# A graph network's last stage: three of 25 node tiles by dense count matrices in place of gathers

## The chip, the cores and the metric

The kernel runs on one core of a Trainium2 chip. The core's engines are named as in the profile: TensorE (PE, its weight loads PEld), VectorE (DVE), ScalarE (ACT), GpSimd (POOL) and SyncE (SP). The metric is the time of one execution on the device in microseconds.

## What is computed

3125 nodes of 128 features and 103125 edges, sorted by destination, each with one of 16 relations and a weight. The kernel computes two graph layers; the change is in the second, whose inputs are the normed node features `h`:

```python
msg = x[src]
seg = dst * r + edge_type
agg = segment_sum(msg, seg, n * r)
cnt = segment_sum(ones, seg, n * r)
agg = (agg / maximum(cnt, 1)[:, None]).reshape(n, r, d)
x_rgcn = einsum('nrd,rdo->no', agg, W) + x @ root + bias
agg_t = segment_sum(msg * w[:, None], dst, n)
x_time = agg_t / clip(deg, 1)[:, None]
xc = x_rgcn + x_time @ tp_w + tp_b
h = relu(xc)
return (h - mean) * rsqrt(var + eps) * gamma + beta
```

## The kernel before

The nodes stand in 25 tiles (NT) of 128. All stages before the last one prepare the edges and compute the first layer; the change touches them only in a few operations that set up columns. `h` is split into three bf16 parts that add up to the f32 value: `H3` holds them in SBUF, and a copy lies in DRAM (`table3`), one row of 384 values for each node.

The last stage goes tile by tile; a tile is a block. The edges of a block lie in chunks of 128. A full block has 34 chunks (BLC), the last block 15. Chunk n only reaches the 16 nodes from RANGE[n] on. Of these each engine does the following.

- POOL (`gather_block`, L562) issues one indirect DMA for each chunk: it brings the source rows of 128 edges into one of 34 slots of `ring`. It may refill a slot when PE has used it (`s_used`) and when ACT has copied the next block's indices (`s_idx`).
- DVE builds the one-hots of five chunks at a time (`onehots(b, u)`, L1019, u = 0 to 6, in three buffers): relation and node (`oh_seg`, 256 columns), node times the edge's weight in three bf16 parts (`oh_tim`, 48 columns), node and relation (`oh_rel`, `oh_typ`). It may build group u when PE has used group u - 2.
- PE (`chunk`, L1617) multiplies each of the chunk's three bf16 parts by `oh_seg` into bank 0 or 1 (a bank holds 32 nodes of 16 relations: a window) and by `oh_tim` into bank 2, and the counts into bank 2 with a matmul of 16 columns.
- ACT copies each finished window from its bank into `aggn` (L1330), and at the end of a block the time sums, the counts and the block's `h` (L1338 to L1340). PE clears the banks with matmuls by zero (L1624 at a block's start, L1628 at a window's).
- PE does the product of block b - 1 (`block_product`, L1648) in block b, after chunk 4: root, time and 16 relation weights in f32, into banks 3 to 7.
- DVE makes the result of block b - 1 from it (`result`, L1041: 16 dependent operations for the relations, then the norm, for which ACT takes a square root, `root_of`, L1317) and `store` hands it to SP. In the program of DVE this stands between `onehots(b, 2)` and `onehots(b, 3)`.

Each engine runs its own list in order; semaphores tie them together. The loop `onehots_block` (L1088), the loop `block` on ACT (L1321) and `block` on PE (L1666) give the order.

Of the kernel before, what the change touches and what calls it, by code (L numbers as in the profile page):

```python
# [16 lines left out]
P = 128  # L17
# [20 lines left out]
def gnn_kernel(nc, x, src, dst, etype, eweight, eweight1, W1, b1, W2, b2, basis, comp, root, bias, tp_w, tp_b,  # L38
# [54 lines left out]
    QD = P // 4  # L93
    QLAST = [max(n for n in range(BLC) if RANGE[n] // QD <= q) for q in range(4)]
    QFIRST = [min(n for n in range(BLC) if (RANGE[n] + RD - 1) // QD >= q) for q in range(4)]
    assert all(QFIRST[q] > QLAST[q - 2] for q in (2, 3)) and QLAST[3] == BLC - 1
    IXEND = [QLAST[0] + 1, QLAST[1] + 1, QLAST[2] + 1, BLC]
    RING = BLC

# [31 lines left out]
    with ExitStack() as ctx:  # L131
# [8 lines left out]
        H = sb("H", [P, NT, F])  # L140
        aggT = sb("aggT", [P, NPAD])
# [3 lines left out]
        ew1C = sb("ew1C", [P, NW])  # L145

# [14 lines left out]
        iota_h = sb("iota_h", [P, RC], I16)  # L161
# [33 lines left out]
        def carve(shape, dt=F32, reset=False):  # L195
# [38 lines left out]
        key_i, lo_i, ok_i = (carve([P, WT, P], I32) for _ in range(3))  # L234
        assert at[0] <= rows_end
        keyW, loW, okW = (v.bitcast(F32) for v in (key_i, lo_i, ok_i))
# [15 lines left out]
        oh_seg = carve([P, 3, RJ, RC], BF16)  # L252
        oh_tim = carve([P, 3, 3 * RD * RJ], BF16)
# [6 lines left out]
        aggn = carve([P, R, P])  # L260
        cntT = carve([R, P])
        inv = carve([P, 2, R])
        timeT = carve([P, 3, P])
        h2Tt = carve([P, P])
        fin = carve([P, 5, F])
        outt = carve([P, F])
# [25 lines left out]
        oh_half = oh_words.bitcast(BF16)  # L292
        oh_lo_b = oh_half[:, 0:2 * HB * P].rearrange("p (a g j c) -> p a g j c", a=2, j=P, c=2)
# [5 lines left out]
        w_eq = sb("w_eq", [P, 2, WC * BW], BF16).rearrange("p a (g j c) -> p a g j c", j=WC, c=2)  # L299
# [55 lines left out]
            sem(n) for n in ("g_trn", "g_rel", "g_blk", "g_chain", "g_var", "g_rt", "g_res", "g_store"))  # L355
        block = ctx.enter_context(nc.Block())
# [30 lines left out]
        def _(sp):  # L387
# [41 lines left out]
            with sp.If(fast == 1):  # L429
# [16 lines left out]
                with sp.Fori(0, NT - 1) as b:  # L446
                    sp.wait_ge(s_res, b + 1)
                    sp.dma_start(out[ds(b * P, P), :], outt).then_inc(s_out, 16)
                sp.wait_ge(s_res, NT)
                sp.dma_start(out[(NT - 1) * P:N, :], outt[0:NLAST, :]).then_inc(s_out, 16)  # L450
                sp.wait_ge(s_out, 16 + 16 * NT)
            with sp.Else():
# [3 lines left out]
                sp.wait_ge(s_cols16, 1)  # L456
# [27 lines left out]
        def _(pool):  # L484
# [16 lines left out]
            g.partition_all_reduce(tw[0:EP, 2:4], tw[0:EP, 0:2], EP, RMAX).then_inc(s_twred, 1)  # L501
# [10 lines left out]
            g.partition_all_reduce(tw[0:EP, 8:9], tw[0:EP, 7:8], EP, RADD).then_inc(s_twred2, 1)  # L512
# [18 lines left out]
            with pool.If(fast == 1):  # L531
# [30 lines left out]
                def gather_block(b, chunks):  # L562
                    for n in range(chunks):
                        if n == 0 or n in IXEND:
                            pool.wait_ge(s_idx, b * 4 + (sum(n >= e for e in IXEND) + 1))
                            pool.sem_inc(s_gate, 1)
# [7 lines left out]
                with pool.Fori(0, NT - 1) as b:  # L574
                    gather_block(b, BLC)
                gather_block(NT - 1, LASTC)
            with pool.Else():
# [4 lines left out]
                pool.wait_ge(s_cols16, 1)  # L582
# [19 lines left out]
        def _(dve):  # L602
# [16 lines left out]
            v.memset(matched, 0.0)  # L619
            v.memset(ix16, 0)  # L620
# [87 lines left out]
            ch.step(v.tensor_tensor(tw[0:EP, 4:5], tw[0:EP, 2:3], tw[0:EP, 3:4], ALU.add))  # L708
            ch.here()
            ch.step(v.tensor_scalar(tw[0:EP, 4:5], tw[0:EP, 4:5], TINY, None, ALU.add))  # L710
            ch.here()
            ch.step(v.reciprocal(tw[0:EP, 4:5], tw[0:EP, 4:5]))
            ch.here()
            ch.step(v.tensor_scalar(tw[0:EP, 5:6], tw[0:EP, 4:5], DECAY, None, ALU.mult))
            ch.here()
            v.scalar_tensor_tensor(tw[0:EP, 6:7], tw[0:EP, 5:6], -1.0, tw[0:EP, 2:3], ALU.mult,
# [29 lines left out]
            v.tensor_copy(iota_h, iota_i)  # L746
# [23 lines left out]
            ch.step(v.scalar_tensor_tensor(keyW, key_i, 1.0, okW, ALU.add, ALU.mult))  # L770
            v.tensor_reduce(matched[:, 0:1], okW.rearrange("p t c -> p (t c)"), AX_X, ALU.add)
# [30 lines left out]
            ch.step(v.scalar_tensor_tensor(seg16, rel16, float(R), tyf16, ALU.mult, ALU.add))  # L802
# [9 lines left out]
            ch.step(v.tensor_scalar(tw[0:EP, 9:10], tw[0:EP, 8:9], TINY, None, ALU.add))  # L812
            ch.here()
            ch.step(v.reciprocal(tw[0:EP, 10:11], tw[0:EP, 9:10]))
            ch.here()
            dve.wait_ge(s_wexp, 2)
# [182 lines left out]
            with dve.If(fast == 1):  # L999

                dve.wait_ge(s_table, 16 * 5)
                v.tensor_copy(iota_t.rearrange("p (d j) -> p d j", j=RJ),
                              iota_f[:, 0:RD].unsqueeze(2).to_broadcast([P, RD, RJ])).then_inc(s_wparts, 1)
                dve.wait_ge(s_wparts, 2)

# [13 lines left out]
                def onehots(b, u):  # L1019
# [6 lines left out]
                    def view(words):  # L1026
                        return words.rearrange("p (d j) -> p d j", j=RJ)[:, :, 0:cn]

                    for oh, f in ((oh_typ, 3), (oh_rel, 1)):
                        last = v.tensor_tensor(view(oh[:, to, :]), view(iota_t),  # L1030
                                               now[:, n:n + cn, f].unsqueeze(1).to_broadcast([P, RD, cn]), ALU.is_equal)
                    last.then_inc(s_rel, 1)
                    for j in range(cn):
                        v.tensor_scalar(oh_seg[:, to, j, :], iota_h, now[:, n + j, 0:1], None, ALU.is_equal)  # L1034
# [693 lines left out]
```

## Time and profile before

| | us |
|---|---|
| median of 3 runs | 1900.83 (1897.72 to 1902.15) |
| the profiled execution | 1905.75 |
| span of the profiled execution | 1903.7 |
| mean granted clock of PE in it | 0.843 of 2.4 GHz |

The profile shows one execution, in microseconds from the start of its span. "Busy" is the time in which an engine had an instruction in work. An instruction's own time is longer than the step from one to the next where they overlap, so steps are read from the starts. The granted clock is 1.0 at 2.4 GHz and 0.5 at 1.2 GHz.

### The profile page before, as it was taken

What the parts mean: (1) busy time and instruction counts of PE and PEld (TensorE: products, weight loads), DVE (VectorE), ACT (ScalarE), POOL (GpSimd) and SP (SyncE); (2) the same over time, 40 slices, a digit from 0 to 9 for tenths busy, and PEclk for the clock granted to TensorE, in tenths of its full rate; (3) what the DMA queues carried; (4) which work ended last, traced back from release to release, by engine and by line L of the source; (5) the groups of instructions that cost most, each with busy time, mean ns of one, the idle gap of its engine ahead of it and who ended that gap; (6) DMA issues with size and microseconds to landing.
All of it is one profiled execution on the core that took longest, in us unless ns stands there. A gap on an engine that the chain in (4) does not pass through costs nothing.

```text
span 1903.7 us, 42935 instructions
## 1 busy us (share of the span) xinstructions
PE 1502.9 (79%) x16187; PEld 1113.9 (59%) x16187; DVE 1170.6 (61%) x3773; ACT 360.7 (19%) x830; POOL 1123.2 (59%) x1087
## 2 busy tenths in 40 slices
PE   3746998995888899668777888778887888878886
PEld 3633665554866677436555666556665666656654
DVE  7989995205898888534554555555555455554554
ACT  7164555000222222310010000000001000000000
POOL 1500000782777774057777777777777777777772
PEclk9977999997599999767888888887788788887887
DMA  4302200311111111023222222332222222222221
GB/s 118 99 1 95 123 2 15 152 65 50 48 47 48 47 49 28 27 82 81 79 78 79 80 78 80 80 80 80 79 79 78 80 78 80 80 79 80 80 78 35
DMA packets 65418, 133.03 MB, mean 70 GB/s; under 512 B 19891, under 2 KB 45478, under 8 KB 64055
## 3 DMA queue, kind: packets, MB, share of 16 engines
q0 software_dynamic: 47280, 99.19, 19.4%
q1 hardware_dynamic: 18052, 32.56, 4.9%
q8 instruction: 70, 1.15, 0.2%
q14 instruction: 16, 0.13, 0.0%
HBM read 114.44 MB, written 17.24 MB: 69 GB/s over the span
## 4 chain that ended last, share of the span: by engine, by line
PE 32%; POOL 24%; DVE 17%; issue 15%; DMA 8%; ACT 2%; DVEq 1%; POOLq 0%; SPq 0%; ACTq 0%
POOL arena L570 17%; PE bank L1640 9%; POOL H L549 7%; PE bank L1472 6%; DMA arena<-table_scratch,arena 6%; DVE oh_words L846 4%; DVE arena L1055 3%; PE bank L1660 3%; PE bank L1643 2%; PE bank L1645 2%; PE bank L1449 2%; PE bank L1476 2%; DMA H<-table_scratch,H 1%; DVE arena L698 1%; PE bank L1489 1%
## 5 line engine op out<-in xcount | busy, mean ns | idle before, releaser
L570 POOL DMA_INDIRECT arena<-table_scratch,arena x831 | 798.6, 961 | 335.0 <-issue 232.0
L1640 PE MATMUL bank<-arena 128*128 128x256 bf16 (+15 forms) x3369 | 589.7, 282 | 58.7 <-DMA arena<-table_scratch,arena 58.4
L1643 PE MATMUL bank<-arena 128*128 128x48 bf16 x2493 | 506.5, 225 | 0.0
L1640 PEld LDWEIGHTS bank<-arena 128*128 128x128 bf16 x3369 | 313.3, 110 | 141.0 <-DMA arena<-table_scratch,arena 68.2
L1030 DVE TENSOR_TENSOR arena<-arena 128x80 bf16<-128x80 bf16 (+1 forms) x342 | 86.6, 294 | 385.2 <-PE bank L1645 381.9
L1643 PEld LDWEIGHTS bank<-arena 128*128 128x128 bf16 x2493 | 278.2, 112 | 1.3
L549 POOL DMA_INDIRECT H<-table_scratch,H x196 | 211.8, 1081 | 64.9 <-issue 54.0
L1472 PE MATMUL bank<-arena,H 128*128 128x400 bf16 x1200 | 229.4, 337 | 3.0 <-DVE H L383 3.0
L1330 ACT COPY arena<-bank 128x512 f32<-128x512 f32 x98 | 59.0, 602 | 879.3 <-PE bank L1645 879.3
L1034 DVE TENSOR_SCALAR arena<-iota_h,arena 128x256 bf16<-128x256 int16 x831 | 181.5, 295 | 0.0
L1645 PE MATMUL bank<-arena 128*16 128x16 bf16 x831 | 157.1, 189 | 0.0
L1645 PEld LDWEIGHTS bank<-arena 128*16 128x16 bf16 x831 | 79.6, 96 | 130.5 <-issue 104.3
L522 POOL TENSOR_TENSOR Wr<-oh_words,compb 128x2048 f32<-128x2048 f32 x1 | 3.6, 3642 | 257.4 <-DVE H L383 257.4
L1472 PEld LDWEIGHTS bank<-arena,H 128*128 128x128 bf16 x1200 | 108.5, 98 | 72.5 <-issue 7.4
L1055 DVE SCALAR_TENSOR_TENSOR arena<-bank,arena 128x128 f32<-128x128 f32 x400 | 140.9, 352 | 14.2
L1628 PE MATMUL bank<-clear,zerob 128*128 128x512 bf16 x98 | 47.6, 485 | 112.4 <-DVE arena L1037 112.4
L1449 PE MATMUL bank<-oh_words 128*128 128x50 bf16 x3600 | 125.3, 193 | 11.4 <-DVE oh_words L860 11.3
L1449 PEld LDWEIGHTS bank<-oh_words 128*128 128x128 bf16 x3600 | 124.6, 105 | 15.3 <-DVE oh_words L860 12.3
L860 DVE TENSOR_TENSOR oh_words<-w_eq,H 128x500 bf16<-128x500 bf16 x360 | 128.6, 412 | 0.0
L846 DVE TENSOR_TENSOR oh_words<-iota,loB 128x2560 bf16<-128x2560 bf16 x80 | 119.0, 1487 | 9.6 <-PE bank L1445 7.9
L1236 ACT COPY arena<-bank 128x500 f32<-128x500 f32 x120 | 69.1, 576 | 259.6 <-PE bank L1449 255.3
L1549 PEld LDWEIGHTS bank<-H 128*128 128x128 f32 x400 | 70.9, 223 | 72.9 <-DMA H<-table_scratch,H 42.9
(248 smaller groups left out, 1877.1 us busy)
## 6 DMA issues: line engine op xcount, KB each, us to landing
arena<-table_scratch,arena POOLq DMA_INDIRECT x831
spill_scratch<-arena SPq DMA_DIRECT2D x4, 2500.0 KB, 7.8
arena<-spill_scratch SPq DMA_DIRECT2D x4, 2500.0 KB, 9.6
H<-table_scratch,H POOLq DMA_INDIRECT x196
table_scratch<-H SPq DMA_DIRECT2D x5, 480.0 KB, 2.9
table_scratch<-H SPq DMA_DIRECT2D x1, 1600.0 KB, 7.1
out_dram<-arena SPq DMA_DIRECT2D x24, 64.0 KB
edge_scratch<-arena SPq DMA_DIRECT2D x1, 1160.2 KB
```

What stands on the lines that cost most here:

```text
L549: g.indirect_dma_start(v_ring[:, n, :], None, table_dram, bass.IndirectOffsetOnAxis(ap=v_ix[:, half * VRING + n:half * VRING + n + 1], axi ...
L570: g.indirect_dma_start(ring[:, n, :], None, table3, bass.IndirectOffsetOnAxis(ap=idxs[:, n:n + 1], axis=0)).then_inc(landed[n // RJ], 16)
L846: v.tensor_tensor(oh_lo_b[:, half], iotas(P, HB // 2, 0, P), pairs(loB[:, ds(c0, HB)], P), ALU.is_equal)
L860: last = v.tensor_tensor(w_dh[:, k % 2, part], w_eq[:, k % 2], pairs(w_part[:, part, ds(c0, BW)], WC), ALU.mult)
L1030: last = v.tensor_tensor(view(oh[:, to, :]), view(iota_t), now[:, n:n + cn, f].unsqueeze(1).to_broadcast([P, RD, cn]), ALU.is_equal)
L1034: v.tensor_scalar(oh_seg[:, to, j, :], iota_h, now[:, n + j, 0:1], None, ALU.is_equal)
L1055: v.scalar_tensor_tensor(fin[:, r % 2, :], bank[4 + r // 4][:, (r % 4) * F:(r % 4 + 1) * F], inv[:, 1, r:r + 1], fin[:, (r + 1) % 2, :], A ...
L1449: mm = t_.matmul(to, w_lo[:, i % 2, w // 2, :, w % 2], w_dh[:, i % 2, part, w // 2, :, w % 2], start=(part == 0), stop=(part == 2))
L1472: mm = t_.matmul(to, H3[:, hi, k * F:(k + 1) * F], block, start=(hi == 0 and k == 0), stop=(hi == NT - 1 and k == 2))
L1640: t_.matmul(bank[q % 2][:, (a0 - q * QD) * R:(a1 - q * QD) * R], row, seg[:, (a0 - d0) * R:(a1 - d0) * R], start=False, stop=False, skip_g ...
L1643: t_.matmul(bank[2][:, 0:3 * P].rearrange("p (k d) -> p k d", d=P)[:, :, d0:d0 + RD], row, tim, start=False, stop=False, skip_group_check= ...
L1645: t_.matmul(bank[2][0:R, 3 * P + d0:3 * P + d0 + RD], typ, rel, start=False, stop=False, skip_group_check=True).then_inc(s_used, 1)
```

## The change

The last three tiles (22 to 24, 309 nodes) are no longer gathered. Their sums are made from `H3`, which lies in SBUF, by dense count matrices. For 16 nodes at a time, in each of blocks 1 to 20, eight windows of two nodes are built: a one-hot of the edges' source within its tile (`d_lo`) is multiplied by a one-hot of source tile, node and relation (`d_key`, 800 columns), by the weights (`d_tim`, three times 50 columns) and by the node (`d_rel`). ACT copies these counts into `S`, DVE splits the weighted ones into three bf16 parts (`dense_times`), and PE multiplies `H3` by `S`, 25 source tiles by three parts, 304 columns each, into bank 2. The five operations of `dense_group` make the one-hots of all 16 nodes except `d_key`, which has one operation for each window. The sums of the three tiles are gathered in `aggD` and `cntD`, and their products and results follow in the last block.

So blocks 0 to 21 remain, all of 34 chunks. In the last of them (21) the products of tiles 22, 23 and 24 stand after chunks 14, 20 and 26, and their results between the one-hots. Tile 21 comes last.

In addition the chunks change: relation and time one-hots now lie in one tile of 19 x 16 columns (`oh_all`), a part of a chunk is one matmul of 304 columns, and the windows in banks 0 and 1 are 26 nodes wide, five to a block instead of four. The three time one-hots of a group become one operation. `root_of` comes after the second window's copy instead of the first's. In the early stages DVE, PE and ACT make the keys and weights of the dense nodes (some three operations of 256 columns, four transposes and two copies, one exponential), and `iota_h` is made 1024 long in four operations.

```diff
+    RK3 = R + 3
+    QD = 26
+    QN = -(-P // QD)
...
+    DT = 3
+    GT = NT - DT
+    DN = 16
+    DW = DN // WD
+    DG = GT - 2
...
+    KD = NT * WD * R
+    KA = 13 * WD * R
+    BUILD, APPLY = 14, 24
...
-                with pool.Fori(0, NT - 1) as b:
-                    gather_block(b, BLC)
-                gather_block(NT - 1, LASTC)
+                with pool.Fori(0, GT) as b:
+                    gather_block(b)
...
+                def dense_group(b):
+
+                    dve.wait_ge(s_dbu, b * DW + 2)
+                    here, half = ds(b * DW + (D0 - DW), DW), DW // 2
+                    v.tensor_tensor(d_eq, iotas(P, half, 1, WC), pairs(keyB[:, here], WC), ALU.is_equal).then_inc(s_deq, 1)
+                    v.tensor_tensor(d_lo, iotas(P, half, 0, P), pairs(loB[:, here], P), ALU.is_equal)
+                    here = ds(b * DW - DW, DW)
+                    v.tensor_tensor(d_typ, iotas(P, half, 0, R), pairs(d_cols[:, 0, here], R), ALU.is_equal)
+                    v.tensor_tensor(d_rel, iotas(P, half, 0, WD), pairs(d_cols[:, 1, here], WD), ALU.is_equal)
...
+                    v.tensor_tensor(d_tim, d_eq.unsqueeze(2).to_broadcast(shape),
+                                    d_part[:, ds(b * half - half, half)].unsqueeze(3).to_broadcast(shape), ALU.mult)
+
+                def dense_onehots(b, w):
+
+                    dve.wait_ge(s_dbu, b * DW + (w + 1))
+                    v.tensor_scalar(d_key[:, w % 2, :], iota_h[:, 0:KD], d_keys[:, ds(b * DW + (w - DW), 1)], None,
+                                    ALU.is_equal).then_inc(s_doh, 1)
+
...
+                def dense_times(b):
+
+                    dve.wait_ge(s_dev, b * DW + (DW + 2))
+                    for k in range(3):
+                        to = S[:, :, (R + k) * DN:(R + k + 1) * DN]
...
-                    for k in range(3):
-                        last = v.tensor_tensor(view(oh_tim[:, to, k * RD * RJ:(k + 1) * RD * RJ]), view(oh_rel[:, to, :]),
-                                               wpart[:, k, n:n + cn].unsqueeze(1).to_broadcast([P, RD, cn]), ALU.mult)
-                    last.then_inc(s_ohr, 1)
...
+                    v.tensor_tensor(oh_all[:, to, 0:cn, RC:].rearrange("p j (k d) -> p k j d", k=3),
+                                    view(oh_rel[:, to, :]).unsqueeze(1).to_broadcast([P, 3, cn, RD]),
+                                    wpart[:, :, n:n + cn].unsqueeze(3).to_broadcast([P, 3, cn, RD]),
+                                    ALU.mult).then_inc(s_ohr, 1)
...
+                with dve.Fori(1, DG + 1) as b:
                     block_columns(b)
-                    for u in range(-(-chunks // RJ)):
+                    for u in range(3):
                         onehots(b, u)
-                        if u == 2:
-                            result(b - 1)
-                            store(b - 1)
-
-                with dve.Fori(1, NT - 1) as b:
-                    onehots_block(b, BLC)
-                onehots_block(NT - 1, LASTC)
-                result(NT - 1)
-                store(NT - 1)
+                    dense_group(b)
+                    result(b - 1, b - 1)
+                    store(b - 1, b - 1)
+                    for u, windows in ((3, (0, 1)), (4, (2, 3, 4, 5, 6)), (5, (7,))):
+                        onehots(b, u)
+                        for w in windows:
+                            dense_onehots(b, w)
+                    dense_times(b)
+                    onehots(b, 6)
+                block_columns(GT - 1)
+                for u in range(len(BUF)):
+                    onehots(GT - 1, u)
+                    if u > 1 and u - 2 <= DT:
+                        tile = GT - 2 if u == 2 else GT + u - 3
+                        result(GT - 4 + u, tile)
+                        store(GT - 4 + u, tile)
+                result(NT - 1, GT - 1)
+                store(NT - 1, GT - 1)
...
+                def dense_window(b, w):
+
+                    act.wait_ge(s_dbu, b * DW + (w + 3))
+                    if w == 0:
+                        act.wait_ge(s_dap, b)
+                    low, high = bank[4 + 2 * (w % 2)], bank[5 + 2 * (w % 2)]
+                    seg = S[:, :, w * WD * R:(w + 1) * WD * R]
+                    sn = KA // (WD * R)
+                    for s0, s1, of, cols in ((0, sn, low, KA), (sn, NT, high, KD - KA)):
+                        a.copy(seg[:, s0:s1], of[:, 0:cols].rearrange("p (s c) -> p s c", c=WD * R))
+                    a.copy(St[:, :, w * WD:(w + 1) * WD],
+                           low[:, KA:KA + WC].rearrange("p (s d) -> p s d", d=WD)).then_inc(s_dev, 1)
+
+                def dense_sums(b):
+
+                    act.wait_ge(s_dap, b + 1)
+                    a.copy(cntD[:, ds(b * DN - DN, DN)], bank[2][0:R, DK + P:DK + P + DN])
+                    a.copy(aggD[:, 0:R, ds(b * DN - DN, DN)], bank[2][:, 0:R * DN].rearrange("p (d r) -> p r d", r=R))
+                    a.copy(aggD[:, R:RK3, ds(b * DN - DN, DN)],
+                           bank[2][:, R * DN:DK].rearrange("p (k d) -> p k d", d=DN)).then_inc(s_dac, 1)
...
+                        if q == 1:
                             root_of(b - 1)
-                    a.copy(timeT.rearrange("p k d -> p (k d)"), bank[2][:, 0:3 * P])
-                    a.copy(cntT, bank[2][0:R, 3 * P:4 * P]).then_inc(s_timd, 1)
-                    a.copy(h2Tt, h2T[:, ds(b * P, P)]).then_inc(s_timd, 1)
-
-                block(0, True, BLC)
-                with act.Fori(1, NT - 1) as b:
-                    block(b, False, BLC)
-                block(NT - 1, False, LASTC)
+                            for w in range(DW if more else 0):
+                                dense_window(b, w)
+                        if q and q <= DT and not more:
+                            root_of(GT - 2 + q)
+                    if more:
+                        dense_sums(b)
+                    ends(b)
...
-                                t_.matmul(bank[q % 2][:, (a0 - q * QD) * R:(a1 - q * QD) * R], row,
-                                          seg[:, (a0 - d0) * R:(a1 - d0) * R], start=False, stop=False,
-                                          skip_group_check=True)
-                        t_.matmul(bank[2][:, 0:3 * P].rearrange("p (k d) -> p k d", d=P)[:, :, d0:d0 + RD], row, tim,
-                                  start=False, stop=False, skip_group_check=True)
-                    t_.matmul(bank[2][0:R, 3 * P + d0:3 * P + d0 + RD], typ, rel, start=False, stop=False,
+                                t_.matmul(bank[q % 2][:, 0:RK3 * QD].rearrange("p (k d) -> p k d", d=QD)[
+                                    :, :, a0 - q * QD:a1 - q * QD], row, moving[:, :, a0 - d0:a1 - d0],
+                                    start=False, stop=False, skip_group_check=True)
...
+                def dense_build(b, w):
+
+                    pe.wait_ge(s_doh, b * DW + (w + 1))
+                    pe.wait_ge(s_dev, b * DW + (w + 1))
+                    if w == 0:
+                        pe.wait_ge(s_fin, b * FS + (R + 2))
+                    h = w % 2
+                    low, high, lo = bank[4 + 2 * h], bank[5 + 2 * h], d_lo[:, w // 2, :, h]
+                    t_.matmul(low[:, 0:KA], lo, d_key[:, h, 0:KA], start=True, stop=True, skip_group_check=True)
+                    t_.matmul(high[:, 0:KD - KA], lo, d_key[:, h, KA:KD], start=True, stop=True, skip_group_check=True)
+                    for k in range(3):
+                        t_.matmul(low[:, KA:KA + WC], lo, d_tim[:, w // 2, k, :, h], start=(k == 0), stop=(k == 2),
+                                  skip_group_check=True)
+                    t_.matmul(bank[2][0:R, DK + P + w * WD:DK + P + (w + 1) * WD], d_typ[:, w // 2, :, h], d_rel[:, w // 2, :, h],
+                              start=False, stop=False, skip_group_check=True).then_inc(s_dbu, 1)
+
+                def dense_apply(b, tiles):
+
+                    for t in tiles:
+                        if t == 0:
+                            pe.wait_ge(s_dtm, b)
+                        for k in range(3):
+                            mm = t_.matmul(bank[2][:, 0:DK], H3[:, t, k * F:(k + 1) * F], S[:, t, :], start=False,
+                                           stop=False, skip_group_check=True)
+                        if t == NT - 1:
+                            mm.then_inc(s_dap, 1)
...
+                with pe.Fori(1, DG + 1) as b:
+                    for n in range(BLC):
                         chunk(b, n, False)
                         if n == RJ - 1:
-                            block_product(b - 1, BLC)
-
+                            block_product(b - 1, b - 1)
+                        if 0 <= n - BUILD < DW:
+                            dense_build(b, n - BUILD)
+                        if n >= APPLY:
+                            dense_apply(b, range(NT * (n - APPLY) // (BLC - APPLY), NT * (n - APPLY + 1) // (BLC - APPLY)))
                 for n in range(BLC):
-                    chunk(0, n, True)
-                with pe.Fori(1, NT - 1) as b:
-                    block(b, BLC)
-                block(NT - 1, LASTC)
-                block_product(NT - 1, LASTC)
+                    chunk(GT - 1, n, False)
+                    if n == RJ - 1:
+                        block_product(GT - 2, GT - 2)
+                    if n in (14, 20, 26):
+                        dense_product(GT - 1 + (n - 14) // 6, (n - 14) // 6)
+                block_product(NT - 1, GT - 1)
```

## Rows read from the trace of the kernel before

**Rows 1.** The page: the busy time of the engines over the span.

```profile
PE 1502.9 (79%) x16187; PEld 1113.9 (59%) x16187; DVE 1170.6 (61%) x3773; ACT 360.7 (19%) x830; POOL 1123.2 (59%) x1087
```

**Rows 2.** The page, a group: busy, mean ns | idle before, releaser.

```profile
L570 POOL DMA_INDIRECT arena<-table_scratch,arena x831 | 798.6, 961 | 335.0 <-issue 232.0 <-ACT arena L1315 82.0 <-PE bank L1645 21.0
```

**Rows 3.** Windows: busy us and instructions of each engine, PE clock, DMA, GB/s.

```profile
1000.00:1200.00 200.00, 161.49 (x1484) 119.49 (x1483) 104.88 (x476) 15.65 (x51) 151.87 (x158) 0.80 0.30 79
```

**Rows 4.** Waits, 900 to 1800: who waited for whom, us, times, longest.

```profile
POOL arena L570 <- issue: 198.7, 652, 0.3
PEld bank L1640 <- DMA arena<-table_scratch,arena: 53.1, 41, 1.9
```

**Rows 5.** Timeline, PE, first and last blocks: start, us, what; SP's last store.

```profile
870.27 0.39 PE L1624 MATMUL bank<-clear,zerob 128*128 128x512 bf16 x1 [1.50 <-ACT arena L1340]
...
1860.69 0.59 PE L1624 MATMUL bank<-clear,zerob 128*128 128x512 bf16 x1 [1.59 <-ACT arena L1340]
...
1882.47 0.77 PE L1655 MATMUL bank<-roots,arena 128*128 128x128 f32 x2 [2.34 <-ACT arena L1330]
...
1890.01 0.39 PE L1662 MATMUL bank<-ident,arena 16*128 16x16 f32 x2
...
1900.50 0.30 SPq L450 DMA_DIRECT2D out_dram<-arena  x1
```

**Rows 6.** Timeline, PE, one block; brackets: idle before it and its releaser.

```profile
1001.40 0.39 PE L1640 MATMUL bank<-arena 128*128 128x256 bf16 x1 [1.17 <-DMA arena<-table_scratch,arena]
...
1006.38 0.80 PE L1655 MATMUL bank<-roots,arena 128*128 128x128 f32 x2
...
1011.77 0.39 PE L1662 MATMUL bank<-ident,arena 16*128 16x16 f32 x2
...
1018.13 0.28 PE L1640 MATMUL bank<-arena 128*128 128x256 bf16 x1
...
1018.85 0.28 PE L1640 MATMUL bank<-arena 128*128 128x256 bf16 x1
...
1024.60 0.61 PE L1628 MATMUL bank<-clear,zerob 128*128 128x512 bf16 x1 [4.97 <-DVE arena L1037]
...
1040.59 0.19 PE L1645 MATMUL bank<-arena 128*16 128x16 bf16 x1
...
1042.28 0.61 PE L1624 MATMUL bank<-clear,zerob 128*128 128x512 bf16 x1 [1.50 <-ACT arena L1340]
...
1135.29 0.49 PE L1655 MATMUL bank<-roots,arena 128*128 128x128 f32 x2
...
1139.95 0.39 PE L1662 MATMUL bank<-ident,arena 16*128 16x16 f32 x2
```

**Rows 7.** Timeline, DVE, same block: the result's first operation.

```profile
1012.31 0.35 DVE L1048 SCALAR_TENSOR_TENSOR arena<-bank,invdeg,biasb 128x128 f32<-128x128 f32 x1 [3.98 <-PE bank L1662]
```

**Rows 8.** Instructions like the new ones: two of PE's timeline, then groups.

```profile
419.72 4.56 PE L1472 MATMUL bank<-arena,H 128*128 128x400 bf16 x26
...
476.27 1.41 PE L1449 MATMUL bank<-oh_words 128*128 128x50 bf16 x30
...
L1034 DVE TENSOR_SCALAR arena<-iota_h,arena x831: 267/280/505, 820.9 to 1868.6; 128x256 bf16<-128x256 int16 x167
...
L1236 ACT COPY arena<-bank x120: 576/576/579, 460.8 to 772.6; 128x500 f32<-128x500 f32 x120
...
L846 DVE TENSOR_TENSOR oh_words<-iota,loB 128x2560 bf16<-128x2560 bf16 x80 | 119.0, 1487 | 9.6 <-PE bank L1445 7.9 <-PEq L366 1.7
L847 DVE TENSOR_TENSOR oh_words<-iota,keyB 128x1000 bf16<-128x1000 bf16 x80 | 53.8, 672 | 0.0
...
L381 DVE CAST H<-aggT 128x640 bf16<-128x640 f32 x5 | 4.1, 820 | 0.2
```

**Rows 9.** Timeline, ACT, same block: the square root of the result.

```profile
1020.68 0.20 ACT L1319 ACTIVATE rowsc<-rowsc 128x1 f32<-128x1 f32 x1 [3.91 <-DVE rowsc L1066]
```

**Rows 10.** Windows, columns as in rows 3: four us after the stall.

```profile
1024.00:1028.00 4.00, 3.40 (x31) 2.62 (x31) 2.23 (x14) 0.00 (x0) 3.09 (x4) 0.50 0.27 74
```

More of the change, by code:

```diff
@@ L445, in _ @@
                 sp.sem_inc(s_out, 16)
-                with sp.Fori(0, NT - 1) as b:
+                with sp.Fori(0, GT - 1) as b:
                     sp.wait_ge(s_res, b + 1)
                     sp.dma_start(out[ds(b * P, P), :], outt).then_inc(s_out, 16)
-                sp.wait_ge(s_res, NT)
-                sp.dma_start(out[(NT - 1) * P:N, :], outt[0:NLAST, :]).then_inc(s_out, 16)
+                for n, tile in enumerate((*range(GT, NT), GT - 1)):
+                    sp.wait_ge(s_res, GT + n)
+                    rows = min(P, N - tile * P)
+                    sp.dma_start(out[tile * P:tile * P + rows, :], outt[0:rows, :]).then_inc(s_out, 16)
                 sp.wait_ge(s_out, 16 + 16 * NT)
@@ L560, in _, with gather_block @@
                 pool.wait_ge(s_table, 16 * 5)
[L562 to L563 removed]
+                def gather_block(b):
+                    for n in range(BLC):
                         if n == 0 or n in IXEND:
[L565 removed]
+                            pool.wait_ge(s_idx, b * QN + (sum(n >= e for e in IXEND) + 1))
                             pool.sem_inc(s_gate, 1)
@@ L1346, in _ @@
+                for q in range(QN):
+                    window(0, q, True)
+                ends(0)
+                with act.Fori(1, DG + 1) as b:
+                    block(b, True)
+                block(GT - 1, False)
                 root_of(NT - 1)
@@ L1661, in block_product @@
                                   start=True, stop=True, skip_group_check=True)
-                    mm = t_.matmul(mixed[:, 2 * F:2 * F + R], cntT, ident[0:R, 0:R], start=True, stop=True,
+                    mm = t_.matmul(mixed[0:m, 2 * F:2 * F + R], counts[:, rows], ident[0:R, 0:R], start=True, stop=True,
                                    skip_group_check=True)
                     mm.then_inc(s_blk, 1)
-                def block(b, chunks):
-                    for n in range(chunks):
+                def block_product(seq, b):
+                    pe.wait_ge(s_wind, b * QN + (QN + 2))
+                    pe.wait_ge(s_timd, b * 2 + 2)
+                    products(seq, aggn, cntT, h2Tt, slice(0, P))
```

233 lines of the change are left out of this document (163 added, 70 removed).

## Prediction

> **What bounds the kernel now.** I read the engines first, then the last stage's instruction groups and waits, then one block on each engine in order of time. No engine stands out in the shares: PE 79%, POOL 59%, DVE 61% [rows 1]. The last stage runs from the first gather to the end, over half the span, and consists of 831 gathers on POOL [rows 2]. There POOL starts a gather every 1.266 us (158 in 200 us, of which 0.96 is the instruction and 0.3 its issue), and its only long entry among the waits is that issue [rows 3, 4]. So POOL never waits for another engine: 34 gathers are 43.0 us, and from block 1's clear (870.27) to block 24's (1860.69) there are 23 periods of 43.06 us [rows 5]. POOL sets the pace, as the change supposes.
>
> The question is how far behind the next bound lies. PE is in order, and a block is a chain on it [rows 6]. It takes chunks 0 to 4 in 4.98 us, from 1001.40, when the gathers have landed, to 1006.38: 0.99 us each, at the low clock. Then comes the product of the block before, 1006.38 to 1012.16, 5.8 us. DVE can only now begin that block's result [rows 7]: its first operation starts at 1012.31, and it must also finish `onehots(b, 3)`, queued behind the result, before PE may take chunk 15. PE has done chunks 5 to 14 by 1019.6 and sits idle 4.97 us, until 1024.60, 12.3 us after the result began. Chunks 15 to 33 last until 1040.78, then it waits 1.50 us for ACT, which takes the last window and the counts, and clears at 1042.28. In this chain PE waited for gathers 41 times, 53 us, in some 21 blocks [rows 4], 2.5 us a block. So PE's own chain is about 43.06 - 2.5 = 40.6 us. The second bound is only 6% below the first.
>
> **The change part by part.** *Gathers.* 22 blocks of 34 = 748 instead of 831: 83 x 1.266 = 105 us less on POOL, if POOL stays the bound.
>
> *Chunks.* The relation and time matmuls of a part become one of 304 columns. At the high clock a chunk takes 0.72 us now (1018.13 to 1018.85) [rows 6]. The 26 matmuls of 400 columns took 4.56 us with the last one's 0.33 in it, so 0.169 each [rows 8]; 304 columns are then 0.129, and the three parts fall from some 0.163 to 0.129 each, or stay where a window's edge splits them (15 of the 34 chunks). I take 0.64 a chunk, bounds 0.62 and 0.72. At the low clock nothing is gained: the columns, 304, are the same.
>
> *Dense building.* Eight windows in each of blocks 1 to 20, each of matmuls of 416, 384, three of 50 and one of 2 columns: 0.176 + 0.163 + 3 x 0.042 (30 of these in 1.41 us, the last one's 0.19 in it) + 0.06 = 0.52 us at the high clock [rows 8], 0.95 at the low one. In the program they come after chunk 14 to chunk 21. The first needs `dense_onehots(b, 0)`, which DVE issues behind the result and `onehots(b, 3)`. So not one of them fills the idle 4.97 us; the first one-hot lengthens it. That one-hot is 800 int16 values: 256 took 0.28 [rows 8], so between that and 3 x 0.28; I take 0.5.
>
> *Dense application.* 25 tiles x 3 parts x 0.129 = 9.7 us a block, after chunks 24 to 33, also behind the wait. Here the Trainium skill speaks otherwise ("TensorE: Matmul & The Clock Gate", section "Back-to-back issue gap"): it gives about 81 ns at 128 columns and 131 at 512 for a sustained stream of weight loads and matmuls; an estimate between them for 304 is 104 ns, 7.8 us a block, and by it the total would be 38 us lower. The rows of this kernel, 0.169 at 400 columns, disagree with it, and I go by them.
>
> *Evacuation and splitting.* ACT copies 850 columns a window; 500 take 0.58 now [rows 8], so about 1.0, less than the 1.16 in which PE does a chunk and a window: hidden, except the last. After the eighth window stand that 1.0, two handovers (0.2) and `dense_times`, five f32 operations over 400 values. 640 took 0.82 [rows 8], so about 0.57 each, 2.9 with handovers (bounds 1.8 and 4). PE covers 4.1 with chunks 22 to 24, 1.9: a new stall of 2.2 us (bounds 1 and 3.5).
>
> *DVE.* `dense_group` is 400, 1024, 128, 16 and 1200 values of bf16: 1000 took 0.67 and 2560 1.49 [rows 8], so 0.15 + 0.52 ns a value, 2.2 us in all. It stands before the result, where DVE waits 3.98 us for the product [rows 7]: nothing. If that cover shrank it would delay the result, and with it PE. The merged time one-hots save 0.1 in the wait. Later one-hots keep ahead of PE.
>
> *Boundary.* ACT's two sums and count copies (some 700 columns) follow the last application instead of a window of 512 and 384 times; the last window is copied beside the applications. I take 1.3 instead of 1.5, and with the two clears 1.8. `root_of` is moved behind window 1; chunk 14 is done 6.5 us after the product, window 1 1.0 later, and ACT computed the root 8.5 after it (1020.68) [rows 9]: nothing. SP stores in another order, POOL has one index wait more: both behind slower work.
>
> *One block, summed:* group 0: 3.2 high, 4.95 low, I take 4.1; product 5.3 (5.05, 1135.29 to 1140.34, to 5.8 [rows 6]); result, one-hots and first key 12.3 + 0.5 = 12.8, with the handover; eight windows and seven chunks 8 x 0.52 + 7 x 0.64 = 8.6, plus 2.0 because PE resumes at the low clock, as it did here (0.50 over the 4 us after the stall [rows 10]) = 10.6; chunks 22 to 24 1.9; stall 2.2; applications 9.7 with nine chunks 5.8 = 15.5; clears 0.5; boundary 1.8. Together 54.7 us, 11.6 more than now. POOL, at 43.0, no longer sets it.
>
> *Early stages.* Three more conversions of 256 values and three operations for the dense keys on DVE's path, a pair of transposes and copies: about 10 x 0.3, I take 3.5 us (0 to 6). The setup of the last stage hides behind its first gathers.
>
> *Last block.* It now has 34 chunks and four results interleaved, and each dense product of tiles 23 and 24 waits for one-hots that wait for the result before. From its clear: clears 0.8, group 0 4.1, product 5.3, until tile 22's product is done 13.5 (result and product side by side), result with one-hots 12.2 (the 12.3 above less a handover), chunk and product 9 (1882.47 to 1890.40 was 7.9 at the low clock), 12.2, two chunks and product 10, 12.1, four chunks 4, ACT 1.6, product 8, result 10 (1890.40 to 1900.50) and store 3.2 [rows 5]: 106 us, against 43.0 from 1860.69 to the end now.
>
> *Total:* 870.3 + 3.5 + 20 x 54.7 + 106 = 2074 us of span. The profiled execution was 1905.75 for 1903.7, and the median is 4.9 below it: 2074 + 2 - 5 = 2071.
>
> **The rivals.** *POOL still sets the pace.* If the windows and applications found cover, a period would stay 43.06 us and the total 870 + 4 + 861 + 106 = 1841 - 3 = 1838: faster. It needs a chain of at most 46.2 us to break even ((1901 + 3 - 980) / 20), and the sum exceeds it by 8.5. For it: PE is idle 5 us in each block. Against it: nothing dense is placed in that idle time, and one-hots, build, evacuation, splitting, application are a chain behind it. 4%. *The clock stays up.* PE is busier, so group 0, the product and the windows after the wait might run at 2.4 GHz: 0.9 + 0.2 + 2.0 less, 51.6 a block, 2009. Against it: the wait of 6 to 7 us is longer than the one after which the clock was 0.50. 15%. *The clock falls more often.* If the new stall and the boundary each drop it to 1.2 GHz, group 0 costs 0.85 more and the first 5 us of applications 2.5 more: 58.1, 2139. The skill's section "HAM oscillation — how this bites in real kernels", on the same page, describes this: bursts separated by waits each start at the low clock. For it: after the waits at the boundary the chunks took 0.99 us [rows 6]. Against it: before the new boundary PE has no waits for gathers. 17%. *The change does less than it says*, and the time stays: the counts of gathers and matmuls are fixed by the program: 1%.
>
> **How the numbers follow.** The forecast, 2071, has 63%. The clock rivals lie at 2009 and 2139; with one microsecond either way for stall, key one-hot and chunk (20 us each), the range is 1995 to 2155. It leaves out the faster rival and the far ends, some 15 to 20%. A measurement can tell 0.2% from no change: faster 4%, same 1%, slower 95%.
>
> **What would show it.** Clears 54 to 55 us apart; POOL waiting for used slots or index copies for some 10 us a block; PE idle 6 to 7 us after chunk 14 with its end released by DVE's first key one-hot; some 2 us idle before the first application; 106 us after the last block's clear. It would be wrong if the clears stay near 43 us apart, if PE does dense work before the result is through, or if the application matmuls take a third less than 0.129.

## The result, and the profile after

The changed kernel takes 2064.22 us (median of 4 runs, 2062.75 to 2066.19), the kernel before 1900.57 beside it: 1.0864 times as long (95% interval 1.0845 to 1.0882), 164 us more. The profiled execution took 2062.96 for a span of 2061.2, at a mean granted clock of 0.891 against 0.843. The forecast was 2071.

The page, engines and then the span in 40 slices (the rows of before are [rows 1]):

```profile
PE 1636.5 (79%) x15862; PEld 1133.1 (55%) x15949; DVE 1276.2 (62%) x3657; ACT 525.8 (26%) x1363; POOL 1062.8 (52%) x1004
...
POOL 1400003927777720777656666666665666665610
PEclk9968999995899995799999999999999999999996
```

PE's share is the same 79%, so the shares alone tell nothing. POOL's row drops from 7 to 6 after the stage's first slices, while the clock's row stays at 9. What changed is who waits. Waits from 900 to 1800 (who, for whom, us, times, longest), which answer to [rows 4]:

```profile
POOL arena L622 <- issue: 158.5, 514, 1.7
POOL arena L622 <- PE bank L1816: 142.0, 47, 6.0
...
PE bank L1854 <- DVE oh_words L1099: 92.1, 16, 5.9
...
POOL arena L622 <- ACT arena L1459: 29.5, 16, 2.5
...
PE bank L1868 <- DVE arena L1113: 36.9, 17, 2.2
```

Before, POOL waited for PE 18.0 us in all in this stretch, never over 0.3 at a time. Now it waits (142.0 + 29.5) / 16 = 10.7 us a block for slots and indices. PE no longer waits for gathers; it waits 5.8 us a block for the first one-hot of the dense part (L1099) and 2.2 for the split counts (L1113). The pace has passed from POOL to PE's chain, which answers to [rows 3].

One block on PE (timeline: start, us, what; brackets: idle before and releaser), to be laid beside [rows 6]:

```profile
1090.71 0.39 PE L1797 MATMUL bank<-clear,zerob 128*128 128x512 bf16 x1 [1.11 <-ACT arena L1465]
1091.15 0.55 PE L1813 MATMUL bank<-arena 128*128 128x304 bf16 x3
...
1094.19 0.49 PE L1823 MATMUL bank<-roots,arena 128*128 128x128 f32 x2
...
1098.85 0.39 PE L1830 MATMUL bank<-ident,arena 16*128 16x16 f32 x2
...
1111.82 0.53 PE L1854 MATMUL bank<-oh_words 128*128 128x416 bf16 x1 [5.75 <-DVE oh_words L1099]
...
1123.44 0.61 PE L1813 MATMUL bank<-arena 128*128 128x304 bf16 x3
...
1127.62 1.70 PE L1868 MATMUL bank<-arena,H 128*128 128x304 bf16 x6 [2.17 <-DVE arena L1113]
...
1130.55 1.34 PE L1868 MATMUL bank<-arena,H 128*128 128x304 bf16 x9
1131.72 0.56 PE L1813 MATMUL bank<-arena 128*128 128x190 bf16 x6
...
1143.20 1.34 PE L1868 MATMUL bank<-arena,H 128*128 128x304 bf16 x9
1145.65 0.39 PE L1797 MATMUL bank<-clear,zerob 128*128 128x512 bf16 x1 [1.11 <-ACT arena L1465]
```

L1797 clears at a block's start, L1813 is a chunk, L1823 to L1830 the product, L1854 a dense window's first matmul, L1868 the application. Read from start to start (the product ends with its last matmul at 1099.24, the short chunks behind 1123.44 at 1125.45), with the forecast's terms beside them:

| us | forecast | measured |
|---|---|---|
| group 0 | 4.1 | 3.04 |
| product | 5.3 | 5.05 |
| result, one-hots, first key | 12.8 | 12.58 |
| eight windows, chunks 15 to 21 | 10.6 | 11.62 |
| chunks 22 to 24 | 1.9 | 2.01 |
| stall for the splitting | 2.2 | 2.17 |
| applications, nine chunks | 15.5 | 16.92 |
| clears and boundary | 0.5 + 1.8 | 0.44 + 1.11 |
| block | 54.7 | 54.94 |

The clears of blocks 2 to 20 lie 54.61 us apart in the mean, in a repeating pattern of 53.54, 55.35 and 54.94. The last row was put at 2.3 and measures 1.55. The two clears at a block's start are its 0.44; the forecast has them in the 1.8, and unless its 0.5 is meant for clears further on, it has them twice.

The clock in the same block (windows: PE's busy us and instructions, granted clock, DMA share, GB/s):

```profile
1108.00:1110.00 2.00, 0.00 (x0) 0.97 0.30 85
1110.00:1112.00 2.00, 0.18 (x1) 0.50 0.43 114
1112.00:1114.00 2.00, 2.00 (x11) 0.50 0.23 66
1114.00:1116.00 2.00, 2.00 (x11) 0.50 0.32 86
1116.00:1118.00 2.00, 2.00 (x16) 0.82 0.24 62
1118.00:1120.00 2.00, 1.84 (x20) 1.00 0.38 98
1124.00:1126.00 2.00, 1.45 (x10) 1.00 0.00 0
1126.00:1128.00 2.00, 0.38 (x2) 0.74 0.15 37
1128.00:1130.00 2.00, 1.78 (x9) 0.50 0.21 62
1130.00:1132.00 2.00, 2.00 (x20) 0.91 0.34 88
```

It falls twice in this block: in the wait for the first key, and again in the new stall. At the boundary, with 1.11 us of idle, it stays up: group 0 takes 3.04 us there, against 4.98 at the low clock in [rows 6].

### The profile page after: what moved, and what is told of

Read it like the earlier page. It is cut to its first block, busy times and chain, and to the rows that moved or that the text cites. A ratio compares the mean times of both kernels' runs of the same rounds, so it can differ in the third digit from the quotient of the medians.

```text
span 2061.2 us, 43621 instructions
## 1 busy us (share of the span) xinstructions
PE 1636.5 (79%) x15862; PEld 1133.1 (55%) x15949; DVE 1276.2 (62%) x3657; ACT 525.8 (26%) x1363; POOL 1062.8 (52%) x1004
## 4 chain that ended last, share of the span: by engine, by line
PE 50%; DVE 25%; issue 10%; POOL 8%; ACT 3%; DMA 2%; DVEq 1%; ACTq 0%; POOLq 0%; SPq 0%
PE bank L1813 12%; PE bank L1868 11%; DVE oh_words L1165 7%; POOL H L601 7%; PE bank L1642 6%; PE bank L1828 4%; DVE oh_words L908 3%; PE bank L1854 3%; PE bank L1816 2%; PE bank L1855 2%; PE bank L1646 2%; PE bank L1619 1%; POOL arena L622 1%; DVE arena L752 1%; DVE oh_words L1110 1%
## 5 line engine op out<-in xcount | busy, mean ns | idle before, releaser
L622 POOL DMA_INDIRECT arena<-table_scratch,arena x748 | 738.5, 987 | 493.2 <-issue 205.4
L1813 PE MATMUL bank<-arena 128*128 128x304 bf16 (+15 forms) x3234 | 473.4, 275 | 55.4 <-DVE arena L1146 30.8
L1813 PEld LDWEIGHTS bank<-arena 128*128 128x128 bf16 x3234 | 247.7, 101 | 102.1 <-DVE arena L1146 20.0
L1868 PE MATMUL bank<-arena,H 128*128 128x304 bf16 x1500 | 240.5, 303 | 43.4 <-DVE arena L1113 43.4
L1455 ACT COPY arena<-bank 128x494 f32<-128x494 f32 (+1 forms) x110 | 64.7, 588 | 734.8 <-PE bank L1816 734.8
L601 POOL DMA_INDIRECT H<-table_scratch,H x196 | 211.1, 1077 | 64.9 <-issue 54.6
L1476 ACT CAST arena<-bank 128x416 bf16<-128x416 f32 x320 | 142.5, 499 | 176.3 <-PE bank L1859 175.1
L1868 PEld LDWEIGHTS bank<-arena,H 128*128 128x128 bf16 x1500 | 132.9, 99 | 89.6 <-DVE arena L1113 45.2
L1854 PE MATMUL bank<-oh_words 128*128 128x416 bf16 x160 | 66.6, 417 | 114.5 <-DVE oh_words L1099 114.5
L1165 DVE SCALAR_TENSOR_TENSOR oh_words<-bank,arena,oh_words 128x128 f32<-128x128 f32 x400 | 140.3, 351 | 14.2
L1642 PEld LDWEIGHTS bank<-arena,H 128*128 128x128 bf16 x1200 | 108.4, 98 | 71.9 <-issue 6.6
L1619 PE MATMUL bank<-oh_words 128*128 128x50 bf16 x3600 | 125.6, 193 | 10.6 <-DVE oh_words L922 10.0
L1619 PEld LDWEIGHTS bank<-oh_words 128*128 128x128 bf16 x3600 | 125.1, 105 | 14.6 <-DVE oh_words L922 11.5
L1099 DVE TENSOR_SCALAR oh_words<-iota_h,ew1C 128x800 bf16<-128x800 int16 x160 | 69.9, 447 | 90.9 <-PE bank L1859 88.6
```

The source lines that it names most:

```text
L601: g.indirect_dma_start(v_ring[:, n, :], None, table_dram, bass.IndirectOffsetOnAxis(ap=v_ix[:, half * VRING + n:half * VRING + n + 1], axi ...
L622: g.indirect_dma_start(ring[:, n, :], None, table3, bass.IndirectOffsetOnAxis(ap=idxs[:, n:n + 1], axis=0)).then_inc(landed[n // RJ], 16)
L1165: v.scalar_tensor_tensor(fin[:, r % 2, :], bank[4 + r // 4][:, (r % 4) * F:(r % 4 + 1) * F], inv[:, 1, r:r + 1], fin[:, (r + 1) % 2, :], A ...
L1476: a.copy(seg[:, s0:s1], of[:, 0:cols].rearrange("p (s c) -> p s c", c=WD * R))
L1619: mm = t_.matmul(to, w_lo[:, i % 2, w // 2, :, w % 2], w_dh[:, i % 2, part, w // 2, :, w % 2], start=(part == 0), stop=(part == 2))
L1642: mm = t_.matmul(to, H3[:, hi, k * F:(k + 1) * F], block, start=(hi == 0 and k == 0), stop=(hi == NT - 1 and k == 2))
```

## The experiments

The theory: PE's own chain now sets the period. The dense build and application stand behind the wait for the result, where nothing covers them, and the clock's falls add to that. Rivals: the dense part costs something else (gathers, early stages, last block); the clock is of no consequence; the place of the application is of no consequence, its work alone is too much.

**No dense work at all** (`e1_no_dense`), one execution: what the dropped gathers bring. Tiles 22 to 24 are not computed.

```diff
-                    dense_group(b)
                     result(b - 1, b - 1)
...
-                        if 0 <= n - BUILD < DW:
-                            dense_build(b, n - BUILD)
-                        if n >= APPLY:
-                            dense_apply(b, ...)
```

> Leaves out all dense work (windows, evacuation, splitting, application, products and results of tiles 22 to 24), so only blocks 0 to 21 remain, with the merged chunks and the five windows of the changed kernel. If POOL is the bound behind the dense work: clears 43.0 us apart, PE waiting for gathers again, in all 869 + 20 x 43.0 + 56 = 1785 us. If instead the merged chunks or the fifth window of a block cost time themselves: 45 us or more a block, 1825 us or more.

1794.33 us, against 1901.12 before on the same chip. The clears lie 43.0 apart (872.18 to 1732.13 over 20), and PE waits for gathers again. So 83 gathers fewer, with the merged chunks, bring 106.8 us; the forecast had 105. The time is 9 us above the 1785 expected, most of it ahead of block 1's clear and behind the last one. Everything the change gives away, 2064.22 - 1794.33 = 270 us, is dense work. By the spans of the two profiled executions, 236 of it lie in the 20 periods and 36 behind the last clear (96.4 against 60.4), less 3 ahead of block 1.

**Built, but not applied** (`e2_no_apply`), one execution: 74 of 75 application matmuls of a block are left out.

```diff
-                        if t == 0:
-                            pe.wait_ge(s_dtm, b)
-                        for k in range(3):
+                        if t < NT - 1:
+                            continue
+                        pe.wait_ge(s_dtm, b)
+                        for k in (2,):
```

> Leaves out 74 of the 75 application matmuls of a block (the last one stays, with its wait, after chunk 33); windows, evacuation and splitting stay. If the chain on PE sets the block: 54.6 - 9.75 for the columns - 2.2 for the wait for the splitting - 1.4 for the low clock behind that wait = 41.3, so POOL sets the pace again at 43.0 us a block, in all about 869 + 860 + 96 = 1825 us. If only the columns count: 44.9 us a block, 1863 us. If the time is lost in the windows or their evacuation: little changes, above 1980 us.

1845.85 us, between the expected 1825 and 1863. The periods lie between 41.8 and 45.3, 43.74 in the mean: close to POOL's pace. Waits, 900 to 1700, of that kernel:

```profile
PE bank L1854 <- DVE oh_words L1099: 88.6, 18, 5.7
...
PE bank L1813 <- DMA arena<-table_scratch,arena: 26.5, 27, 1.9
...
POOL arena L622 <- PE bank L1816: 13.1, 43, 0.3
```

PE still waits 4.9 us a block for the key, but gathers arrive late for it now and then, and POOL hardly waits. So building alone brings the chain just up to POOL's pace. It costs 51.5 us over the run without dense work: 0.74 x 20 = 15 in the periods and 39 behind the last clear, where the products of three tiles are interleaved (99.2 us against 60.4), less 2 ahead of block 1. The application, with its stall and its low clock, is the larger part: 218 us, 10.9 a block.

**Application three chunks later** (`e3_apply_27`): chunks 25 to 27 move into the stall.

```diff
-    BUILD, APPLY = 14, 24
+    BUILD, APPLY = 14, 27
```

> One number: the applications begin after chunk 27 instead of chunk 24. If PE idles 2.2 us because the splitting is only 1.95 us of chunks behind it, and then runs at the low clock for some us: both go, 3.4 us a block, in all 2064 - 68 = 1996 us. If the clock falls all the same: 2.0 us a block, 2024 us. If the wait only moves: 2064 us.

2000.29 us (1998.77 to 2003.41), 1.0525 times before (1.0507 to 1.0542). Timeline of PE, one block:

```profile
1014.43 1.34 PE L1868 MATMUL bank<-arena,H 128*128 128x304 bf16 x9 [0.18 <-DVE arena L1113]
...
1029.10 0.39 PE L1797 MATMUL bank<-clear,zerob 128*128 128x512 bf16 x1 [1.11 <-ACT arena L1465]
```

The stall is 0.18 here and 0.07 or 0.08 in the other blocks, instead of 2.17; the nine matmuls behind it run at the high clock, and the clears lie 51.19 apart in the mean. That is 3.4 us a block less: 2.1 of stall, 0.9 of low clock in the applications (the mean of all blocks), and 0.4 in the windows with chunks 15 to 21, which take 11.2 instead of 11.5 to 11.9.

**Application of the block before, in the wait** (`e4_apply_in_wait`): the same matmuls, but those of block b - 1's counts now follow chunks 5 to 14 of block b, in front of the wait. The copy of the sums follows a block later, `root_of` goes back behind window 0, and the last block applies group 20.

```diff
+                        if RJ <= n < 3 * RJ and not first:
+                            dense_apply(b - 1, range(NT * (n - RJ) // (2 * RJ), NT * (n - RJ + 1) // (2 * RJ)))
                         if 0 <= n - BUILD < DW:
                             dense_build(b, n - BUILD)
-                        if n >= APPLY:
-                            dense_apply(b, ...)
```

> The application of block b's counts moves to chunks 5 to 14 of block b + 1, where PE waits for the result; the root goes back behind the first window. If the dense work cost what it did because it stood behind the result's wait: PE's block is 3.0 + 5.05 + 6.95 + 9.75 + 9.5 + 8.1 + 1.6 = 44 us with the clock up, against POOL's 43.0: clears 43 to 45 us apart, in all 869 + 1 + 20 x 44 + 98 = 1848 us, faster than before the change. If the application costs its time wherever it stands, only the wait for the splitting and its low clock go: 1996 us.

1857.39 us (1854.96 to 1862.4): 0.9779 times before (0.9761 to 0.9797), so faster than both kernels, by 43.7 and 207 us. Timeline of PE:

```profile
1002.35 0.39 PE L1804 MATMUL bank<-clear,zerob 128*128 128x512 bf16 x1 [1.50 <-ACT arena L1465]
...
1011.69 0.95 PE L1875 MATMUL bank<-arena,H 128*128 128x304 bf16 x6
...
1026.21 1.34 PE L1875 MATMUL bank<-arena,H 128*128 128x304 bf16 x9
1027.38 0.34 PE L1861 MATMUL bank<-oh_words 128*128 128x416 bf16 x1
```

The same stretch as in [rows 3] and with its columns:

```profile
1000.00:1200.00 200.00, 191.25 (x1575) 130.67 (x1574) 135.44 (x498) 50.96 (x170) 151.87 (x159) 1.00 0.29 79
```

The applications (L1875) now lie where PE was idle, and the first window (L1861) follows without a gap. PE is busy 191 of 200 us at a granted clock of 1.00, POOL starts 159 gathers in it, as before the change, and the periods are 44.3. The work is the same as in the changed kernel; its place, with the stall and the low clock that hang on it, is worth 54.6 - 44.3 = 10.3 us a block. That settles the third rival. By the spans this kernel still takes 61 us more than the one without dense work: 27 in the periods and 37 behind the last clear (97.4 against 60.4), less 4 ahead of block 1. So the last block, with its three more products and results, is now the larger part; no run here puts these elsewhere.

**Zeros in the wait** (`f1_fill_wait`): PE works in the wait, the order stays. 22 matmuls of zeros of 512 columns.

```diff
+                        if n == BUILD:
+                            for _ in range(22):
+                                t_.matmul(bank[2], zerob, clear[:, 0:512], start=False, stop=False, ...)
                         if 0 <= n - BUILD < DW:
                             dense_build(b, n - BUILD)
```

> The changed kernel, with 22 matmuls of zeros (512 columns, added to bank 2) after chunk 14 of each of the 20 blocks, so that TensorE is busy in the wait for the result instead of idle. All results stay as they are. One theory: the wait itself lets the granted clock fall to half, and the first three windows and chunks after it then run at half speed (pairs of a window and a chunk 1.99, 1.99 and 1.61 us, against 1.27 at full clock), so that a block loses some 1.8 us to it: with the wait filled the pairs all take 1.27, a block 52.8 us, and the kernel 2064 - 20 x 1.8 = 2028 us (2015 to 2045). Rival: the clock falls for what the windows are, not for the wait, or what follows the wait goes at the pace of ScalarE's copies (0.89 + 0.22 us a window) anyway: 2060 to 2075, as the zeros only fill the wait. Against both: the zeros reach past the end of the wait: over 2080.

2021.15 us (2018.32 to 2023.07), 43 us below the changed kernel. One block, PE:

```profile
1098.23 4.69 PE L1882 MATMUL bank<-clear,zerob 128*128 128x512 bf16 x21 [0.16 <-issue]
1103.81 0.35 PE L1854 MATMUL bank<-oh_words 128*128 128x416 bf16 x1 [0.89 <-DVE oh_words L1099]
...
1113.49 0.61 PE L1813 MATMUL bank<-arena 128*128 128x304 bf16 x3
...
1117.67 0.95 PE L1868 MATMUL bank<-arena,H 128*128 128x304 bf16 x6 [2.17 <-DVE arena L1113]
...
1131.98 1.34 PE L1868 MATMUL bank<-arena,H 128*128 128x304 bf16 x9
```

The trace has records of 21 of the 22. The first key is waited for as before; the zeros cover all but 0.89 us of it. But windows and chunks 15 to 21 now take 9.68 us (1103.81 to 1113.49) instead of 11.62. So ScalarE's copies don't set their pace. The low clock does, at 1.94 us in this block (1.8 to 2.2 in the others from block 2 on). In 7 of 18 blocks the clock still falls at the stall; those periods are some 53.2, the others 51.7.

**Zeros in the stall too** (`f2_fill_both`): nine more.

```diff
+                        if n == APPLY:
+                            for _ in range(9):
+                                t_.matmul(bank[2], zerob, clear[:, 0:512], start=False, stop=False, ...)
```

> As f1, and 9 more matmuls of zeros in front of the first application, in the stall of 2.17 us there. If that stall too lets the clock fall (0.50 from about 1128.0 to 1130.4 in the changed kernel, where nine applications took 1.17 us), the first 2.5 us of the applications go at full clock: 1.2 us a block less than f1, 2004 us (1990 to 2025). If the clock stays up there once the wait is filled (the stall alone is then no reason for a fall): f1's own time, within 5 us. If the zeros delay the first application: above f1 by up to 20 us.

2008.84 us (2004.27 to 2010.83). The periods from block 2 on are all 51.6 to 51.8. The applications with their nine chunks take 15.65 us wherever the clock is up (in the block of f1 above, 1117.67 to 1133.32), 16.9 to 17.2 where it falls. The two low stretches together cost 54.61 - 51.72 = 2.9 us a block, 55 us of the 164 by the medians. With the clock up in these blocks the kernel is still 108 us slower than before (1900.78 beside it), and `e4`, which moves the application, lies another 151 us lower. So the clock is of consequence, but the order is the larger part.

## Why the prediction was right, and where not

**The bound.** Right. The second bound was read from the trace of before as 40.6 us, only 6% below POOL's. The run without dense work keeps POOL's 43.0, and building alone uses up the room. The rival in which POOL still sets the pace would have needed the dense work to find cover. It found none in this order, and nearly all of it in the order of `e4`, so that rival was judged rightly on the order and not on the amount of work.

**The gathers.** 105 us forecast, 106.8 shown by the run without dense work.

**The wait.** "Not one of them fills the idle 4.97 us; the first one-hot lengthens it": 12.58 us from the product's end to the first window, 12.8 forecast, and the idle part grew to 5.75. DVE's timeline, columns as in [rows 7]:

```profile
1099.40 0.35 DVE L1158 SCALAR_TENSOR_TENSOR oh_words<-bank,invdeg,biasb 128x128 f32<-128x128 f32 x1 [1.62 <-PE bank L1830]
...
1111.27 0.76 DVE L1099 TENSOR_SCALAR oh_words<-iota_h,ew1C 128x800 bf16<-128x800 int16 x2
...
1124.57 0.57 DVE L1108 CAST arena<-oh_words 128x400 bf16<-128x400 f32 x1 [1.81 <-ACT oh_words L1477]
...
1127.00 0.57 DVE L1113 CAST arena<-oh_words 128x400 bf16<-128x400 f32 x1
```

`dense_group` cost nothing: DVE is still idle 1.62 us before the result's first operation, where it had 3.98. The five operations of the splitting take 0.57 each, as estimated from the 640-value copy [rows 8], and the stall is 2.17 against 2.2.

**The windows: mis-sized.** Forecast 0.52 us a window at the high clock. In `f1`, where the clock stayed up, a window takes 0.62 (1103.81 to 1104.43): the steps are 0.19, 0.16, 0.17 and 0.10, so the three matmuls of 50 columns, put at 0.126, take 0.17, and the one of two columns, put at 0.06, takes the 0.10. The seven chunks step by 0.60 to 0.70, and a window's clear of some 0.2 lies among them: the stretch is 9.68 against 8.6. The surcharge for the low clock was put at 2.0 and is 1.94.

**The applications: a step that failed.** The duration was right: nine matmuls step by 1.17 us (1130.55 to 1131.72), 0.130 each, 0.129 forecast from the 400-column rows [rows 8]. So the estimate of 104 ns, set beside it in the prediction, falls. Of the Trainium skill's page "TensorE: Matmul & The Clock Gate" another section, "Wait — 56ns, not 53.3ns?", has a stream of matmuls step by its columns at 2.4 GHz plus about 2.5 ns; an estimate for 304 columns is 129 ns, and this trace agrees with it. What failed is the clock: the prediction let the whole term run at 2.4 GHz, and the new stall dropped it in two blocks of three, for 1.3 to 1.4 us each. The rival with more falls had this, priced at 2.5.

**The clock as a whole: half of each rival.** Group 0 was put at 4.1, between its two levels. It takes 3.04, at the high one. PE waits for no gather there and idles 1.11 us at the boundary; that this is the reason was argued, not shown. In `e4` the clock stays up behind 1.50 us of idle, which is the boundary's wait before the change; there the low clock followed, also in the block at 1646.17, where no gather was waited for and group 0 took 4.25. "The clock stays up" was right there. "The clock falls more often" was right at the stall. Between them the forecast's middle was near by compensation: -1.1 and -0.25 at group 0 and product, +1.4 at the applications. What "the clock stays up" would give was priced at 51.6 a block and 2009 us; with the zeros of `f2`, which make it so, 51.72 and 2008.84 were measured. That the totals meet so closely is chance: block 1's clear comes 6 us earlier there than forecast and the last block is shorter too, while block 1 takes 54.47 and the median lies 6 us above the span of the profiled execution instead of 3 below.

**The early stages: mis-sized.** +3.5 us forecast, but block 1's clear comes at 868.96, not 873.8; in the seven kernels with the new early stages it lies between 867.72 and 872.18, mean 869.8, against 870.27 [rows 5]. The added operations cost nothing that can be seen.

**The last block: mis-sized.** 106 us forecast, 96.4 measured (from about 1964.8). Its products on PE:

```profile
1968.34 0.49 PE L1823 MATMUL bank<-roots,arena 128*128 128x128 f32 x2
...
1973.00 0.39 PE L1830 MATMUL bank<-ident,arena 16*128 16x16 f32 x2
...
1980.67 0.46 PE L1823 MATMUL bank<-roots,arena 128*128 128x128 f32 x2 [0.46 <-DVE oh_words L1165]
...
1985.31 0.39 PE L1830 MATMUL bank<-ident,oh_words 16*128 16x16 f32 x2
...
1997.39 1.04 PE L1813 MATMUL bank<-arena 128*128 128x133 bf16 x6 [8.31 <-DVE arena L1146]
1998.47 0.80 PE L1823 MATMUL bank<-roots,arena 128*128 128x128 f32 x2
...
2004.22 0.39 PE L1830 MATMUL bank<-ident,oh_words 16*128 16x16 f32 x2
...
2016.71 0.97 PE L1813 MATMUL bank<-arena 128*128 128x266 bf16 x6 [9.50 <-DVE arena L1146]
```

The order was right: each later product waits for one-hots behind a result, with 8 to 9.6 us of idle. But the late products were priced by the 7.9 us of the last product before [rows 5], which ran at a mean granted clock of 0.62. Here a chunk or two go ahead of each, the clock rises in its first half (0.81 in the mean from 1998.47 to 2004.61), and it takes 6.1. The chunks with their products came to 7.2 and 8.0 instead of 9 and 10, the last product to 6.9 instead of 8, group 0 and clears to 3.5 instead of 4.9, tile 22's product 1.2 earlier.

**The total.** Span: 2074 forecast, 2061.2 measured, the difference -4.8 (early), +2 (20 blocks) and -10 (last block). The step from span to median was put at -3 and came out +3, as the profiled execution lay below the median this time. The sign came from the chain, and so did the three large additions to a block: the first key, the windows with their stall, the applications. That the block meets the forecast to 0.2 us is in part luck: +1.0 for the windows and +1.4 for the applications stand against -1.1 for group 0, -0.75 for clears and boundary and -0.5 for product and wait.

## What to carry to other kernels

When a change takes work from the bound, first sum up the in-order chain of the second engine: here only 2.5 us of 43 were free, and work put behind that chain's longest wait came at full price. The same work put into the wait, one block late, made the kernel 2% faster than it was. So look for the largest idle gap of the engine that gets the new work, and ask what of the work is ready when the gap begins. Price a product or a burst by the clock that its own predecessor leaves, not by the one row at hand.

## What was not expected of the hardware

The same stall of 2.17 us was followed by the low clock in some blocks and not in others of one kernel. Of the changed kernel, PE before the application in two neighbouring blocks:

```profile
1018.60 0.95 PE L1868 MATMUL bank<-arena,H 128*128 128x304 bf16 x6 [2.17 <-DVE arena L1113]
...
1072.55 1.70 PE L1868 MATMUL bank<-arena,H 128*128 128x304 bf16 x6 [2.17 <-DVE arena L1113]
```

Six matmuls take 0.95 or 1.70 us. That makes the repeating pattern of periods, 53.54 against 55 us. With zeros in the wait ahead of it the stall cost the low clock in 7 blocks of 18, with both filled in none. The 1.50 us at a block's boundary were followed by the low clock before the change and by the high one in `e4`. The length of a wait alone did not tell whether the clock falls.
